# Two graph-attention layers: row factors stored by group, values on GpSimd, vectors loaded as rows, a shorter elu, lag 16

## The chip, the cores and the metric

The kernel runs on one core of a Trainium2 chip. The metric is the device time in microseconds of one execution, as the median of several runs. The core has TensorE (matrix products and turns, written PE in the profile), VectorE (DVE), ScalarE (ACT), GpSimd (POOL) and SyncE (SP, which here only issues DMAs). Each engine works through its own list in order; semaphores tie them together. ScalarE and SyncE issue DMAs, which 16 DMA engines carry out.

## The reference

Two attention layers over 4096 nodes with 128 features. `adj` is a 4096 x 4096 int32 matrix with about two ones in each row.

```python
def layer0(x, feat, adj, W, b, w1, b1, w2, b2):
    h = feat @ W.T + b
    logits = (h @ w1 + b1)[:, None] + (h @ w2 + b2)[None, :]
    bias = -1e9 * (1.0 - (adj > 0))
    return softmax(leaky_relu(logits, 0.01) + bias, axis=-1) @ x

def layer1(x, adj, W, a):
    h = x @ W
    e = leaky_relu((h @ a[:128])[:, None] + (h @ a[128:])[None, :], 0.2)
    return elu(softmax(where(adj > 0, e, -1e12), axis=1) @ h)

x = layernorm(x + layer0(x, ...))
x = layernorm(x + layer1(x, ...))
```

A row with no neighbour gets the mean of all rows. Each exponential of a leaky relu of a sum is written by the kernel as a maximum of products: a weight is `max(r_i, t_j) * mask`, with a row factor `r` for each receiving node and the factors `t` and `b` for each sending node; `b` is multiplied into the values.

## The kernel before

The 4096 receiving nodes are four groups of 1024 (two blocks of 512), the sending nodes 32 tiles of 128. Segments 0 to 3 are the groups in layer 0, segments 4 to 7 the same groups in layer 1. In a segment, TensorE multiplies each of the 32 value tiles with that tile's weights into two accumulators, one for each block (products, L985). VectorE makes the weights of a tile in one operation of 128 x 1024 (make_weights, L757): row factors from `r_rows`, `factor_t`, mask. It runs ahead of TensorE by a ring of 4 tiles; in segments 5 to 7 the ring is longer, as parts of `mask_t` are free.

**Masks.** `adj` is read once, in 64 chunks of 1 MB, two DMAs each, by SyncE into three slots (L318). ScalarE turns a chunk into bytes (make_mask, L470), TensorE turns it (turn_mask, L930), ScalarE copies it into `mask_t` (store_mask, L478), where it stays for layer 1. ScalarE's list is a loop over chunks n: store_mask(n), make_mask(n + 2), and then, by the place `at` of n in its group of 16, other work: keep_agg at 3 and 4 (L536, copies an accumulator), load_r at 5, normalise at 9 and 12 (L542), make_factors and load_resid at 13 and 15. TensorE turns two chunks for every four tiles, behind jt 1 and 3 of the four.

**Row factors.** r of layer 0 is made once, turned by TensorE and stored as 32 rows (store_r0, L504). r of layer 1 is made for each block of 512 nodes in make_factors (L556), as a column over the partitions, and stored from there through `r1_cols` (L563); from the second block on, ScalarE waits ahead of that DMA for the store before it. load_r reads 1024 factors back, broadcast to all partitions.

**Behind a segment.** TensorE turns the sums of a block (turn_agg, L997, layer 0, at jt 1 and 4 of the next segment; project_agg, L1008, layer 1). Layer 0: VectorE divides and adds (add_rows), takes the moments, GpSimd takes the root (L415), ScalarE normalises, VectorE makes the scores of layer 1 (score_rows, L814), GpSimd adds up the rows (L425). Layer 1: divide_rows, then elu_parts on ScalarE (relu of minus x at L630, relu of x at L634, one exponential at L637), GpSimd adds the residual (L430), VectorE joins them (L851). In the last segment block 14 (the first of the two) runs ahead of block 15 by LAG products (LAST_ORDER), so that its epilogue lies beside products.

**Start.** ScalarE loads `w0`, the vectors and the biases as columns or broadcasts (L446 to L450), SyncE one vector (L348) and the features (L350). VectorE makes the scores of 24 tiles (L660), TensorE those of 8. The maximum of the scores goes through TensorE (L946 to L950). VectorE makes three values (make_value, L701) and then in segment 0 one value behind each tile's weights. GpSimd meanwhile adds up x for the mean (L397 to L405).

## Time and profile before

| | |
|---|---|
| median of 3 runs | 549.83 us (548.94 to 550.22) |
| the profiled execution | 552.73 us, span 550.9 us |
| TensorE, weight load | 501.9 us (91%), 242.8 us (44%) |
| VectorE | 432.0 us (78%) |
| ScalarE | 238.5 us (43%) |
| GpSimd | 85.0 us (15%) |
| mean granted clock of TensorE | 0.974 |
| DMA | 85.48 MB, mean 155 GB/s |

The span runs from the first to the last instruction of the profiled execution. Busy time is summed for each engine; TensorE's weight load runs beside its matmuls. "L985" is a line of the kernel. A bracket `[1.47 <-DVE weights L757]` in a timeline says that the engine was idle for 1.47 us before this piece and what ended that. The granted clock 1.00 is TensorE's full clock (2.4 GHz), 0.50 its lower level (1.2 GHz).

### The profile page before, as it was taken

The page shows a single profiled execution, that of the slowest core. Times are in us where ns is not written, and L with a number is a line of the kernel's source. Part 1 is how long each engine was busy: PE and PEld are TensorE (multiplying, and loading weights), DVE is VectorE, ACT ScalarE, POOL GpSimd, SP SyncE. Part 2 cuts the span into 40 slices and gives each one's busy share as a digit, 9 for nine tenths or more (in the row PEclk, how much of TensorE's full clock was granted, in tenths as well). Part 3 has the DMA queues.
Part 4 walks back from the last instruction along what each step waited for, and adds up shares of the span by engine and source line. Part 5 has one row for each costly group of instructions (what it writes and reads, how often), then busy time and mean ns, then how long its engine had stood idle before and what let it go on. Part 6 is the DMA issues. An engine that isn't in the chain of part 4 may idle for free.

```text
span 550.9 us, 4943 instructions
## 1 busy us (share of the span) xinstructions
PE 501.9 (91%) x1427; PEld 242.8 (44%) x1427; DVE 432.0 (78%) x896; ACT 238.5 (43%) x422; POOL 85.0 (15%) x76
## 2 busy tenths in 40 slices
PE   6698899999976999939999998999999999999990
PEld 4344354554433444414444443444444444444440
DVE  4699986898834979618798799989997999799322
ACT  2776556677456577444763412102311231023133
POOL 0350010103000122001230033102110211021111
PEclk9999999999997999969999999999999999999995
DMA  7999879888789889888854300010120011001100
GB/s 246 383 387 372 281 240 319 269 287 287 150 198 305 268 305 222 193 224 297 266 186 99 36 19 19 1 39 1 38 76 0 2 39 38 0 1 38 39 19 19
DMA packets 49275, 85.48 MB, mean 155 GB/s; under 512 B 8257, under 2 KB 8673, under 8 KB 49249
## 3 DMA queue, kind: packets, MB, share of 16 engines
q1 hardware_dynamic: 39648, 76.56, 44.4%
q10 hardware_dynamic: 9600, 8.62, 5.4%
q8 instruction: 11, 0.18, 0.2%
q14 instruction: 16, 0.12, 0.1%
HBM read 80.94 MB, written 4.23 MB: 155 GB/s over the span
## 4 chain that ended last, share of the span: by engine, by line
PE 66%; DVE 10%; DMA 10%; ACT 7%; issue 3%; POOL 3%; ACTq 1%; POOLq 0%; SPq 0%; DVEq 0%
PE acc L985 59%; DMA adj_in<-in_adj_dram 6%; DVE weights L757 4%; DMA r_dram<-factor_r 4%; ACT mask L470 3%; PE turned L930 3%; PE misc L1008 1%; POOL x_sum L425 1%; DVE mask_t L660 1%; DVE agg L814 1%; DVE values L701 1%; ACT rows L542 1%; PE misc L997 1%; POOL rstd L415 1%; ACTq L528 1%
## 5 line engine op out<-in xcount | busy, mean ns | idle before, releaser
L985 PE MATMUL acc<-weights,values 128*128 128x512 f32 x752 | 342.5, 600 | 8.2 <-DVE weights L757 8.2
L757 DVE SCALAR_TENSOR_TENSOR weights<-r_rows,factor_t,mask_t 128x1024 f32<-128x1024 f32 x188 | 237.5, 1295 | 59.3 <-PE acc L985 40.3
L985 PEld LDWEIGHTS acc<-weights,values 128*128 128x128 f32 x752 | 138.6, 193 | 156.8 <-issue 143.7
L470 ACT ACTIVATE mask<-adj_in 128x1024 fp8e4<-128x1024 int32 x128 | 129.1, 1049 | 28.2 <-DMA adj_in<-in_adj_dram 28.1
L985 PE MATMUL acc<-mask_t,values 128*128 128x512 f32 x272 | 119.2, 592 | 0.0
L757 DVE SCALAR_TENSOR_TENSOR mask_t<-r_rows,factor_t,mask_t 128x1024 f32<-128x1024 f32 x68 | 88.5, 1353 | 3.9 <-PE acc L985 3.9
L985 PEld LDWEIGHTS acc<-mask_t,values 128*128 128x128 f32 x272 | 51.4, 190 | 63.1 <-issue 60.7
L478 ACT ACTIVATE mask_t<-turned 128x512 f32<-128x512 f32 x64 | 38.0, 594 | 77.9 <-PE turned L930 68.7
L415 POOL TENSOR_TENSOR rstd<-variance,half_neg 128x4 f32<-128x4 f32 x16 | 26.9, 1684 | 193.8 <-DVE variance L801 193.8
L930 PEld LDWEIGHTS turned<-ident,mask 128*128 128x128 f32 x256 | 32.6, 145 | 41.7 <-issue 30.8
L542 ACT ACTIVATE adj_in<-adj_in,shift_n,rstd 128x128 f32<-128x128 f32 x32 | 13.2, 482 | 76.3 <-DVE shift_n L805 76.3
L930 PE MATMUL turned<-ident,mask 128*128 128x128 f32 x256 | 40.0, 281 | 5.4 <-ACT mask L470 5.4
L425 POOL TENSOR_TENSOR x_sum<-x_sum,rows 128x128 f32<-128x128 f32 x31 | 25.6, 824 | 63.8 <-ACT rows L542 61.9
L430 POOL TENSOR_TENSOR adj_in<-adj_in 128x512 f32<-128x512 f32 x8 | 15.0, 1874 | 131.2 <-ACT adj_in L634 131.2
L536 ACT ACTIVATE agg<-acc 128x512 f32<-128x512 f32 x16 | 9.5, 592 | 59.0 <-PE acc L985 45.5
L542 ACT ACTIVATE rows<-rows,shift_n,rstd 128x128 f32<-128x128 f32 x32 | 13.1, 481 | 12.1 <-DVE shift_n L805 12.1
L814 DVE SCALAR_TENSOR_TENSOR agg<-rows,u_rows 128x128 f32<-128x128 f32 x64 | 17.2, 323 | 0.3
L701 DVE TENSOR_SCALAR values<-mask_t,factor_b 128x127 f32<-128x127 f32 x32 | 15.4, 488 | 2.3 <-ACT values L493 2.3
L630 ACT ACTIVATE adj_in<-adj_in,recip_neg 128x128 f32<-128x128 f32 x32 | 10.2, 390 | 16.0 <-DVE recip_neg L845 16.0
L997 PE MATMUL misc<-ident,agg 128*128 128x128 f32 x32 | 5.8, 313 | 11.7 <-ACT agg L536 11.7
L829 DVE TENSOR_SCALAR empty<-misc 128x2 f32<-128x2 f32 x16 | 1.8, 152 | 15.7 <-PE misc L1008 15.7
L401 POOL TENSOR_TENSOR mask_t<-mask_t 128x512 f32<-128x512 f32 x6 | 11.4, 1905 | 9.4 <-DMA mask_t<-in_x_dram 9.2
(123 smaller groups left out, 194.9 us busy)
## 6 DMA issues: line engine op xcount, KB each, us to landing
adj_in<-in_adj_dram SPq DMA_DIRECT2D x128, 512.0 KB, 5.3
mask_t<-in_L_gnn_inlayer_dram SPq DMA_DIRECT2D x8, 256.0 KB, 6.1
mask_t<-in_x_dram SPq DMA_DIRECT2D x4, 512.0 KB, 11.0
r_rows<-r_dram ACTq DMA_DIRECT2D x4, 512.0 KB, 3.9
rows<-in_x_dram ACTq DMA_DIRECT2D x8, 256.0 KB, 10.8
x_dram<-rows ACTq DMA_DIRECT2D x8, 256.0 KB, 3.4
adj_in<-x_dram SPq DMA_DIRECT2D x8, 256.0 KB, 2.7
out_dram<-adj_in ACTq DMA_DIRECT2D x8, 256.0 KB, 2.0
```

Source lines behind the costliest of these rows:

```text
L401: G.tensor_tensor(x_parts, x_parts, lanes[:, 2 * k + u], ALU.add).then_inc(x_sum_step, 1)
L415: G.tensor_tensor(rstd[:, :], variance[:, :], half_neg[:, :], ALU.pow).then_inc(rstd_made, 1)
L425: G.tensor_tensor(x1_sum[:, :], x1_sum[:, :], rows[e % 2][:, s, :], ALU.add).then_inc(sum_added, 1)
L430: G.tensor_tensor(relu_pos[f % 2], relu_pos[f % 2], flat(rows1[f % 2][:, :, :]), ALU.add).then_inc(resid_added, 1)
L470: A.activation(mask[:, n % 2, h * 2 * BLOCK:(h + 1) * 2 * BLOCK], flat(adj_in[:, n % SLOTS, 2 * h:2 * h + 2, :]), ACT.Relu, scale=BIG, sat ...
L478: A.activation(mask_t[:, g, q, u * BLOCK:(u + 1) * BLOCK], turned[n % 2][:, :], ACT.Copy).then_inc(mask_stored, 1)
L542: ins = A.activation(tiles[:, s, :], tiles[:, s, :], ACT.Identity, bias=shift_n[:, s:s + 1], scale=rstd[:, s:s + 1])
L701: V.tensor_scalar(values[:, t, 1:D], x_in[:, t, 1:D], x_in[:, t, 0:1], factor_b[0][:, t:t + 1], ALU.subtract, ALU.mult).then_inc(values_re ...
L757: V.scalar_tensor_tensor(place_of(n), r_rows[:, seg % 2, :], factor_t[layer][:, jt:jt + 1], mask_bytes(g, q, k, 0, GROUP), ALU.max, ALU.mu ...
L814: ins = V.scalar_tensor_tensor(agg[:, s * D:(s + 1) * D], rows[e % 2][:, s, :], 1.0, u1_rows[:, k, :], ALU.mult, ALU.mult, accum_out=score ...
L930: ins = turn(turned[n % 2][:, k * P:(k + 1) * P], words[:, k, :], ident[:, :])
L985: ins = mm(acc[seg % 2][b][:, :], values[:, jt, :], place_of(n)[:, b * BLOCK:(b + 1) * BLOCK], start=jt == 0, stop=jt == TILES - 1)
```

## The change

- **Row factors of layer 1.** make_factors no longer stores. `factor_r1` holds all columns. At jt 30 of segments 1 to 4 TensorE turns the eight columns of one group (turn_r1) into `misc[1]`; ScalarE copies them to `r1_tiles` (8 x 128) and stores them with one DMA (store_r1): at `at` 2 of groups 2 and 3, behind the first six make_values1, and behind the last. turn_agg of the second block of segments 2 to 4, and the first project_agg, wait for that copy.
- **Values of layer 0.** VectorE makes values 0 to 7, GpSimd 8 to 31, ahead of its sum of x.
- **Small vectors.** `w0_1`, `w0_2` and `b0` are loaded as three rows of one tile and turned by TensorE first of all; the two biases are single words that a second matmul adds; `a1` is two rows, turned beside `w1`; the first row of `w1` is broadcast by a matmul.
- **Elu.** relu(x) and exp(x) are taken from the raw sums, and min(exp(x), 1) is added in place of exp(-relu(-x)) - 1. The constant 1 falls out in the norm that follows. One pass of relu and `recip_neg` go; the exponential becomes four operations.
- **LAG** is 16, not 14.

```diff
-    LAG = 14
+    LAG = 16
+        VECTOR_VALUES = 8
-        r1_cols = r_dram[1].rearrange("(b k p) -> b p k", p=P, k=K)
+        r1_v = r_dram[1].rearrange("(g t p) -> g t p", p=P, t=GROUP // P)
-                sp.wait_ge(r_stored[1], 16 * (2 * g + 2))
+                sp.wait_ge(r_stored[1], 16 * (g + 1))
-            sp.dma_start(w_pair[:, 1:2], w0_2.rearrange("(h o) -> h o", o=1)).then_inc(w0_loaded, 16)
...
+            for t in range(VECTOR_VALUES, TILES):
+                if t == VECTOR_VALUES:
+                    pool.wait_ge(factors_made, 3)
+                if t % 8 == 0:
+                    pool.wait_ge(x_loaded[t // 8], 16)
+                G.tensor_scalar(values[:, t, 1:D], x_in[:, t, 1:D], x_in[:, t, 0:1], factor_b[0][:, t:t + 1],
+                                ALU.subtract, ALU.mult).then_inc(values_by_pool, 1)
...
-            act.dma_start(w_pair[:, 0:1], w0_1.rearrange("(h o) -> h o", o=1)).then_inc(w0_loaded, 16)
-            act.dma_start(b_col[:, :], b0.rearrange("(h o) -> h o", o=1)).then_inc(biases_loaded, 16)
-            act.dma_start(b_pair[:, 0:1], b0_1.partition_broadcast(P)).then_inc(biases_loaded, 16)
-            act.dma_start(b_pair[:, 1:2], b0_2.partition_broadcast(P)).then_inc(biases_loaded, 16)
+            for k, vec in enumerate((w0_1, w0_2, b0)):
+                act.dma_start(vec_rows[k:k + 1, :], vec.rearrange("(o h) -> o h", o=1)).then_inc(vec_loaded, 16)
+            for k, one in enumerate((b0_1, b0_2)):
+                act.dma_start(b_two[:, k:k + 1], one.rearrange("(o h) -> o h", o=1)).then_inc(biases_loaded, 16)
...
-                if e >= 1:
-                    act.wait_ge(r_stored[1], 16 * e)
-                act.wait_ge(factors1_made, e + 1)
-                with nc.allow_non_contiguous_dma(reason="512 words, once for each block"):
-                    act.dma_start(r1_cols[e], factor_r[1][:, t]).then_inc(r_stored[1], 16)
+            def store_r1(g):
+                act.wait_ge(r1_turned, g + 1)
+                if g >= 1:
+                    act.wait_ge(r_stored[1], 16 * g)
+                A.activation(r1_tiles[:, :], misc[1][0:GROUP // P, 0:P], ACT.Copy).then_inc(r1_kept, 1)
+                act.wait_ge(r1_kept, g + 1)
+                act.dma_start(r1_v[g], r1_tiles[:, :]).then_inc(r_stored[1], 16)
...
+                if g >= 2 and at == 2:
+                    store_r1(g - 2)
...
             for b in range(BLOCKS - 2):
                 make_values1(b)
+            store_r1(GROUPS - 2)
...
             A.activation(sum_wide, misc[0][:, 0:D], ACT.Copy).then_inc(sum_wide_kept, 1)
+            store_r1(GROUPS - 1)
...
-                    ins = A.activation(relu_neg[par][:, piece], raw[par][:, piece], ACT.Relu, scale=recip_neg[:, s:s + 1])
-                ins.then_inc(relu_neg_made, 1)
+                    ins = A.activation(relu_pos[par][:, piece], raw[par][:, piece], ACT.Relu, scale=recip[:, s:s + 1])
+                ins.then_inc(relu_pos_made, 1)
                 for s in range(K):
                     piece = slice(s * D, (s + 1) * D)
-                    ins = A.activation(relu_pos[par][:, piece], raw[par][:, piece], ACT.Relu, scale=recip[:, s:s + 1])
-                ins.then_inc(relu_pos_made, 1)
-                act.wait_ge(relu_neg_made, f + 1)
-                A.activation(relu_neg[par], relu_neg[par], ACT.Exp, scale=-1.0).then_inc(elu_exp_made, 1)
+                    ins = A.activation(elu_exp[par][:, piece], raw[par][:, piece], ACT.Exp, scale=recip[:, s:s + 1])
+                ins.then_inc(elu_exp_made, 1)
...
-                V.scalar_tensor_tensor(flat(rows1[par][:, :, :]), relu_neg[par], -1.0, relu_pos[par], ALU.add, ALU.add).then_inc(y_made, 1)
+                V.scalar_tensor_tensor(flat(rows1[par][:, :, :]), elu_exp[par], 1.0, relu_pos[par], ALU.min, ALU.add).then_inc(y_made, 1)
...
-                if jt + 3 < TILES:
+                if jt + 3 < VECTOR_VALUES:
                     make_value(jt + 3)
...
             pe.wait_ge(const_ready, CONSTS)
+            pe.wait_ge(vec_loaded, 16 * 3)
+            turn(misc[0][:, 2 * P:2 * P + 3], vec_rows, ident[0:3, 0:3]).then_inc(vec_turned, 1)
             turn_features(0)
...
-                if seg == 0:
+                if seg == 0 and jt < VECTOR_VALUES:
                     pe.wait_ge(values_ready, jt + 1)
+                elif seg == 0:
+                    pe.wait_ge(values_by_pool, jt - VECTOR_VALUES + 1)
...
+            def turn_r1(g):
+                pe.wait_ge(factors1_made, 2 * g + 2)
+                pe.wait_ge(num_made, 2 * g + 2)
+                turn(misc[1][0:GROUP // P, 0:P], factor_r1[:, g * GROUP // P:(g + 1) * GROUP // P], ident[:, :]).then_inc(r1_turned, 1)
...
+                if e >= 3 and e % 2 == 1:
+                    pe.wait_ge(r1_kept, e // 2)
...
                 if e == BLOCKS:
+                    pe.wait_ge(r1_kept, GROUPS)
...
+                        if jt == 30:
+                            turn_r1(seg - 1)
```

## Rows read from the trace of the kernel before

**Rows 1.** The page: busy time, its share of the span, and instructions.

```profile
PE 501.9 (91%) x1427; PEld 242.8 (44%) x1427; DVE 432.0 (78%) x896; ACT 238.5 (43%) x422; POOL 85.0 (15%) x76
```

**Rows 2.** Windows: length; busy PE, PEld, DVE, ACT, POOL; granted clock, DMA share, GB/s.

```profile
95.00:134.50 39.50, 39.00 (x125) 19.33 (x125) 32.67 (x81) 28.28 (x39) 5.38 (x7) 1.00 0.86 283
134.50:172.30 37.80, 29.30 (x93) 14.43 (x92) 22.14 (x32) 20.41 (x30) 3.84 (x4) 0.94 0.84 206
209.20:246.40 37.20, 28.92 (x94) 14.65 (x92) 22.23 (x32) 20.43 (x30) 3.88 (x4) 0.90 0.86 206
423.00:480.00 57.00, 57.00 (x146) 26.26 (x145) 53.41 (x81) 10.42 (x28) 8.13 (x4) 1.00 0.06 19
```

**Rows 3.** Timeline of the start: start, duration, engine, line, operation [idle before, releaser].

```profile
2.15 0.45 ACTq L449 DMA_DIRECT2D b_pair<-in_L_gnn_b_dram  x1
...
5.12 0.36 DVE L653 COPY mask_t<-w_pair 128x128 f32<-128x128 f32 x2 [5.12 <-DMA w_pair<-in_L_gnn_w_dram]
```

**Rows 4.** DMA issues: issuer, count, size of each, median us to landing.

```profile
r_dram<-factor_r ACTq DMA_DIRECT2D x8, 2.0 KB, 11.2
...
w_pair<-in_L_gnn_w_dram SPq DMA_DIRECT2D x1, 0.5 KB, 1.9
...
b_col<-in_L_gnn_b_dram ACTq DMA_DIRECT2D x1, 0.5 KB, 4.8
```

**Rows 5.** Timeline of ScalarE near 150 us, then two windows of 4 us.

```profile
149.50 2.26 ACTq L528 DMA_DIRECT2D rows<-in_x_dram  x1
...
151.80 0.60 ACT L478 ACTIVATE mask_t<-turned 128x512 f32<-128x512 f32 x1 [6.06 <-issue]
...
142.00:146.00 4.00, 4.00 (x14) 1.98 (x13) 3.44 (x3) 3.05 (x6) 0.00 (x0) 1.00 0.63 44
...
240.00:244.00 4.00, 0.00 (x0) 0.00 (x0) 0.36 (x1) 1.39 (x2) 0.00 (x0) 0.50 0.97 316
```

**Rows 6.** The chain in order of time; the last row is of the timeline.

```profile
94.55 3.44 PE acc L985 x8
...
98.42 0.44 PE misc L997 x4
...
171.18 1.12 PE misc L997 x4
...
245.26 1.12 PE misc L997 x4
...
309.01 0.60 PE L997 MATMUL misc<-ident,agg 128*128 128x128 f32 x4
```

**Rows 7.** Timeline of ScalarE at the end of segment 0.

```profile
94.36 0.60 ACT L478 ACTIVATE mask_t<-turned 128x512 f32<-128x512 f32 x1 [1.39 <-PE turned L930]
```

**Rows 8.** Segment 0's timeline; then lines L701, L425: ns min/median/max, first and last start.

```profile
23.61 4.37 POOL L401 TENSOR_TENSOR mask_t<-mask_t 128x512 f32<-128x512 f32 x2 [3.46 <-DMA mask_t<-in_x_dram]
...
30.79 1.94 DVE L757 SCALAR_TENSOR_TENSOR weights<-r_rows,factor_t,mask_t 128x1024 f32<-128x1024 f32 x1 [1.28 <-ACT mask_t L478]
...
44.03 3.67 PE L985 MATMUL acc<-weights,values 128*128 128x512 f32 x8 [1.47 <-DVE weights L757]
...
L701 DVE TENSOR_SCALAR values<-mask_t,factor_b x32: 334/340/1293, 20.9 to 81.9; 128x127 f32<-128x127 f32 x32
...
L425 POOL TENSOR_TENSOR x_sum<-x_sum,rows x31: 452/598/1508, 123.8 to 345.6; 128x128 f32<-128x128 f32 x31
```

**Rows 9.** Timeline of the tail: last weights, last products, block 15's epilogue.

```profile
510.85 3.67 DVE L757 SCALAR_TENSOR_TENSOR weights<-r_rows,factor_t,mask_t 128x1024 f32<-128x1024 f32 x3
...
531.29 3.60 PE L985 MATMUL acc<-weights,values 128*128 128x512 f32 x8
...
535.38 0.60 ACT L536 ACTIVATE agg<-acc 128x512 f32<-128x512 f32 x1 [0.47 <-ACT adj_in L542]
...
539.07 1.28 ACT L630 ACTIVATE adj_in<-adj_in,recip_neg 128x128 f32<-128x128 f32 x4 [3.09 <-DVE recip_neg L845]
...
541.65 1.26 POOL L430 TENSOR_TENSOR adj_in<-adj_in 128x512 f32<-128x512 f32 x1 [8.62 <-ACT adj_in L634]
```

More of the change, by code:

```diff
@@ L90, in gat_resnorm_pair_kernel @@
         u1_rows = sb("u1_rows", [P, 2, D])
-        score = [sb(f"score{k}", [P, TILES, 2]) for k in range(2)]
+        score1 = sb("score1", [P, TILES, 2])
         factor_b = [sb(f"factor_b{k}", [P, TILES]) for k in range(2)]
         factor_t = [sb(f"factor_t{k}", [P, TILES]) for k in range(2)]
-        factor_r = [sb(f"factor_r{k}", [P, TILES]) for k in range(2)]
-        negated = sb("negated", [P, TILES])
+        factor_r1 = sb("factor_r1", [P, TILES])
+        r1_tiles = sb("r1_tiles", [GROUP // P, P])
         extremes = sb("extremes", [P, 2])
@@ L116, in gat_resnorm_pair_kernel @@
         recip = sb("recip", [P, K])
-        recip_neg = sb("recip_neg", [P, K])
         stats = sb("stats", [P, K, 6])
@@ L139, in small @@
             return early(2)[:, (12 + k) * P:(12 + k + n) * P]
-        w0_sb, w1_sb, w1_first, w1_t, b_wide, u1_wide, ones, x_sum, product = [small(k) for k in range(9)]
+        w0_sb, w1_sb, w1_t, b_wide, u1_wide, ones, x_sum, product = [small(k) for k in range(8)]
         u0_rows = small(9, 2)
@@ L146, in gat_resnorm_pair_kernel @@
         x_parts = small(16, 4)
+        vec_rows = small(20)[0:3, :]
+        a_rows = small(21)[0:2, :]
+        b_two = small(22)[0:1, 0:2]
+        score0 = small(23)[:, 0:2 * TILES].rearrange("p (t k) -> p t k", k=2)
+        factor_r0 = small(24)[:, 0:TILES]
+        negated = small(25)[:, 0:TILES]
         terms = small(28, 24)
@@ L209, in gat_resnorm_pair_kernel @@
         r_tiles_kept = sem("r_tiles_kept")
+        r1_turned = sem("r1_turned")
+        r1_kept = sem("r1_kept")
         values_ready = sem("values_ready")
+        values_by_pool = sem("values_by_pool")
         x_sum_step = sem("x_sum_step")
@@ L376, in _ @@
             sp.wait_ge(r_stored[0], 16)
-            sp.wait_ge(r_stored[1], 16 * BLOCKS)
+            sp.wait_ge(r_stored[1], 16 * GROUPS)
             for k in range(2):
@@ L459, in _ @@
             act.dma_start(w1_sb, w1).then_inc(w1_loaded, 16)
-            act.dma_start(w1_first, w1[0, :].partition_broadcast(P)).then_inc(w1_loaded, 16)
-            for k in range(2):
-                act.dma_start(a_pair[:, k:k + 1], a1[k * D:(k + 1) * D, :]).then_inc(w1_loaded, 16)
+            act.dma_start(a_rows, a1.rearrange("(k h) o -> k (h o)", k=2)).then_inc(w1_loaded, 16)
             def make_mask(n):
@@ L517, in load_r @@
                 else:
-                    act.wait_ge(r_stored[1], 16 * 2)
+                    act.wait_ge(r_stored[1], 16)
                 act.dma_start(r_rows[:, seg % 2, :],
@@ L842, in divide_rows @@
                 dve.wait_ge(den_made, e + 1)
[L843 to L845 removed]
+                V.reciprocal(recip[:, :], den[:, :]).then_inc(recip_made, 1)
             def sum_elu(f):
@@ L947, in _ @@
             pe.wait_ge(b_wide_made, 1)
-            mm(misc[1][:, 404:406], b_wide, w_pair[:, :], start=True, stop=True).then_inc(ext_turned, 1)
+            mm(misc[1][:, 404:406], b_wide, w_cols[:, 0:2], start=True, stop=False)
+            pe.wait_ge(biases_loaded, 16 * 2)
+            mm(misc[1][:, 404:406], ones[0:1, :], b_two, start=False, stop=True).then_inc(ext_turned, 1)
             pe.wait_ge(ext_diag_made, 1)
@@ L956, in turn_r0 @@
                 pe.wait_ge(r_factors_made, 1)
-                turn(misc[1][0:TILES, 0:P], factor_r[0][:, :], ident[:, :]).then_inc(r_turned, 1)
+                turn(misc[1][0:TILES, 0:P], factor_r0, ident[:, :]).then_inc(r_turned, 1)
             def turn_w1():
-                pe.wait_ge(w1_loaded, 16 * 4)
-                turn(misc[0][:, 0:P], w1_sb, ident[:, :]).then_inc(w1t_done, 1)
+                pe.wait_ge(w1_loaded, 16 * 2)
+                turn(misc[0][:, 0:P], w1_sb, ident[:, :])
+                mm(misc[0][:, 3 * P:4 * P], ones[0:1, :], w1_sb[0:1, :], start=True, stop=True)
+                turn(misc[0][:, P:P + 2], a_rows, ident[0:2, 0:2]).then_inc(w1t_done, 1)
             def make_u1():
```

70 lines of the change are left out of this document (31 added, 39 removed).

## The prediction

> **What bounds the kernel now.** I read the page first: TensorE is busy for 91% of the span [rows 1], so it is the bound except where it has holes. The windows by stage say where these are. From 423 to 480 us 57.00 us hold 57.00 us of TensorE work, so nothing done to the other engines can gain anything there. Two windows differ: 134.5 to 172.3 us has 29.30 busy of 37.80, and 209.2 to 246.4 us has 28.92 of 37.20, where the window ahead of them has 39.00 of 39.50 [rows 2]. The rest lies in the start, in short waits of segment 0, and behind the last product, which ends at 534.9 us [rows 9].
>
> The two holes have one cause. In make_factors ScalarE stores the row factors one word at a time. Such a DMA carries 2 KB and needs 11.2 us to land [rows 4], and the second make_factors of a segment waits at r_stored for the first one's store. The timeline shows ScalarE behind it: an input load whose issue takes 2.26 us, and the next mask stored at 151.80 us, after 6.06 us of idleness [rows 5]. Meanwhile the DMA engines are busy and move next to nothing: a share of 0.63 with 44 GB/s at 142 to 146 us [rows 5], where the undisturbed window moves 283 GB/s at 0.86 [rows 2]. So adjacency chunks come late too, ScalarE's masks with them, and TensorE meets that some 10 us later, as an agg that isn't there. After such a wait the granted clock is down at 0.50 (240 to 244 us, TensorE idle throughout) [rows 5], and four turns that take 0.44 us take 1.12 [rows 6].
>
> **Segments 1 to 3, the main term.** I measure a segment from one turn_agg of an even block to the next: 98.42 to 171.18 is 72.8 us, on to 245.26 is 74.1 us, on to 309.01 is 63.8 us [rows 6]. The work in one is 32 tiles at 1.72 us (3.44 for two) = 55.0; 16 mask turns, four turns each like a turn_agg, at 0.44 us = 7.0; two turn_agg = 0.9 [rows 6]; and the idle 0.50 us of the undisturbed window [rows 2], which stays: 63.4. Segment 3 has 12 mask turns left, so 61.7.
> The change stores a group's factors once, as eight rows of 128 words, after TensorE has turned them. The long landing, the wait for it and the small packets go. Added on TensorE: one turn for each group, between 0.11 (a quarter of 0.44) and 0.28 us (a quarter of 1.12) [rows 6]; I take 0.15. Added on ScalarE, one iteration ahead of keep_agg: a copy of 128 columns, below the 0.60 us of one of 512 [rows 7], and a DMA issue of some 0.4 us. What hides them is the 1.39 us that ScalarE idles there, ahead of the store at 94.36 us [rows 7]: its wait for the turn at jt 30 ends one tile and one turn (1.9 us) after the mask turn that it has just answered with store_mask and make_mask, which take longer than that. If the cover failed, up to 1.0 us a segment would land on the path. Queued behind the new wait on ScalarE are store_mask and keep_agg, for which TensorE waits; behind the new waits on TensorE (turn_r1 for factors1_made, turn_agg for r1_kept) are all products. But a group's last factors follow the chunk that TensorE turns at jt 23, and it asks for them at jt 30, seven tiles or 12 us later. I cost these waits at nothing.
> Segment 1 goes from 72.8 to 63.6, a gain of 9.2; segment 2 from 74.1 to 63.6, 10.5; segment 3 from 63.8 to 61.9, 1.9 (it is only rid of the low clock at its start). Together 21.6. What is late next is the counted 0.50 us. SyncE's load_r, whose wait changes its count, serves segments 5 to 7 and has tens of microseconds in hand. Segment 4 gets one turn more: 0.15 lost.
>
> **Start, small vectors.** VectorE has both broadcasts done at 5.48 us, having waited for the column vectors [rows 3]. The change puts a wait for three row DMAs, and a turn, ahead of everything on TensorE, and a copy on VectorE ahead of the broadcasts. No such row DMA is in the trace; the nearest are the vectors of the same bytes, 1.9 us from issue on SyncE's queue and 4.8 us for b_col on ScalarE's [rows 4]. The third takes the place of the DMA issued at 2.15 us [rows 3], so it lands at 4.1 to 6.9 us; then come turn, copy and broadcasts, an estimated 0.9 us from the 0.36 us of the two broadcasts. Against 5.48 us that is from 0.5 us earlier to 2.3 later. I take a landing at 4.4 us, near the lower end, because b_col's queue was filled by packets of one word that now go: 0.2 us gained. The extra matmul for the biases (0.1 to 0.3 us) stands against three small VectorE operations that go; I count nothing.
>
> **Segment 0, values by GpSimd.** VectorE makes a value in 0.34 us alone and up to 1.29 us beside GpSimd [rows 8]; 24 of 32 move. It limits the start of the segment: TensorE waits 1.47 us for it at 44.03 us, at tile 8 [rows 8]. Until then it loses values 8 to 10, so 1.0 to 3.9 us, and the 1.47 should go. The cost is SBUF time shared with GpSimd. Beside 128x512 additions a value was stretched by 0.95 us and one weights operation, at 30.79 us, took 1.94 us [rows 8], some 0.65 more than its like. A value is a quarter of such an addition, so some 0.24 us for each: about what the additions cost VectorE in these 20 us now, and they move behind 45 us, where it has room. I take 1.3 gained, range 0 to 1.6. The Trainium skill speaks against this edit: "GPSIMD Engine Reference", Performance versus the Vector engine, keeps elementwise work on VectorE, as GpSimd is about twice as slow, and its Key points name contention with VectorE operations of two SBUF inputs, as the weights operation is. By that rule the edit would gain nothing, 1.3 us less than I sum; the row at 30.79 us agrees with the contention.
> GpSimd's price of a value has no row. Nearest are its 128x128 additions, 0.45 to 1.51 us [rows 8]; I take 1.0, as two scalars are read as well. It starts on tile 8 when the second part of x is there, 23.6 us [rows 8], and must be done by tile 31, which begins near 92.8 us (94.55 less one tile, [rows 6]). 24 at 1.0 end at 48 us, 24 at 1.51 at 60: hidden. The sum of x follows, three times the 4.37 us of two additions [rows 8], and is asked for near 94 us: hidden too.
>
> **Elu, and lag 16.** In segments 4 to 7 nothing is gained, TensorE being full. In the tail the chain of block 15 runs keep_agg 535.38, divide, negative relu 539.07, positive relu, GpSimd's addition 541.65, normalise [rows 9]. The negative relu (1.18 us up to the next, its 1.28 less the overlap) and recip_neg (0.2 us, a small VectorE operation) go: 1.4 us. The exponential, now four operations like the relus, takes about 1.2 us beside GpSimd's 1.26 [rows 9], level with it. Block 14's epilogue shortens by the same and starts 1.72 us earlier (two more block products behind it). keep_agg(15) now starts at 535.38 though the last product ends at 534.89, as ScalarE was normalising block 14 [rows 9]; with 3.1 us in hand it follows 0.2 us behind the product: 0.3 gained. Lag 16 draws block 0's last tile forward by 1.7 us, near 519.4 us; VectorE has its last weights at 514.5 [rows 9]: covered. Tail: 1.7 gained (1.2 to 2.0).
>
> **Sum.** 21.6 - 0.15 + 0.2 + 1.3 + 1.7 = 24.7 us (24.65). Against the profiled execution, 552.73 us (a span of 550.9 and 1.8 around it), this gives 528.1. The median of the runs is 2.9 us lower, 549.83, and the same step gives 525.1 us.
>
> **Rivals.** (a) The holes stay in part: chunk traffic at a share of 0.86 has little slack, and two input loads with slow issues stay at the same place. For it speaks the issue of 2.26 us [rows 5]; against it, the end of segment 0, with two such loads and no hole (TensorE goes on at 94.55, [rows 6]), and the 316 GB/s reached at 240 to 244 us [rows 5]. Half of the two holes gives 525.1 + 9.9 = 535. (b) Start and values go wrong mildly: the rows land at 6.9 us (2.5 us against my value) and VectorE gains nothing (1.3): 529. (c) Slower than before: GpSimd's operation with two pointer operands is far dearer than any row. TensorE begins to starve in segment 0 when a value takes over (92.8 - 23.6)/24 = 2.9 us, and the gain is eaten at 2.9 + 24.7/24 = 3.9 us; at 4.5 us the time is 525.1 + 24 x 1.6 = 563. Only a large fixed cost could do it, since additions on four times the data take 2.2 us. (d) The new store doesn't end the long landing, its eight rows sitting behind queued chunks: nobody waits for it within 10 us, so the time is the forecast's, and its chance is in it.
>
> **Chances.** Forecast 0.70 (522 to 528), (a) 0.14 (528 to 538), (b) 0.11, better than 522 0.02, (c) 0.03. Faster by over 0.2% (about what a measurement of this kernel can tell from no change) 0.96, same 0.01, slower 0.03. Range 521 to 533: it leaves out the worse half of (a), (c), and little else.
>
> **What would show it.** Right: even turn_agg 63 to 64 us apart in segments 1 and 2; no long idle time of ScalarE ahead of a mask store near make_factors; no window with a DMA share over 0.5 and under 150 GB/s ahead of 250 us; no wait of 1.47 us at tile 8; from the last product to the end 1.7 us less. Wrong: TensorE waiting for GpSimd's values, holes at the same segment ends, or broadcasts done later than 5.48 us.

## The result, and the profile after

The changed kernel takes 530.96 us (median of 4 runs, 530.68 to 531.15); the kernel before, on the same chip beside it, 550.03 us (548.94 to 551.53). The ratio is 0.9651 (95%: 0.9627 to 0.9675): faster by 19.07 us. The forecast was 525.1 us in a range of 521 to 533. The profiled execution took 530.68 us, 22.05 us less than the profiled one of before (552.73).

The page of the changed kernel: its span, busy times and DMA packets.

```profile
span 528.9 us, 4946 instructions
...
PE 499.9 (95%) x1437; PEld 243.2 (46%) x1437; DVE 424.0 (80%) x863; ACT 234.3 (44%) x418; POOL 120.5 (23%) x100
...
DMA packets 43977, 85.43 MB, mean 162 GB/s; under 512 B 3049, under 2 KB 3374, under 8 KB 43950
```

TensorE does the same work in 22 us less span [rows 1]. Its two holes are gone, and so is the stretch in which the DMA engines were busy and moved next to nothing. The windows of [rows 2] and [rows 5] again (length; busy PE, PEld, DVE, ACT, POOL; granted clock, DMA share, GB/s):

```profile
95.00:134.50 39.50, 38.98 (x129) 19.73 (x128) 32.58 (x80) 27.92 (x38) 5.31 (x6) 1.00 0.85 285
134.50:172.30 37.80, 37.80 (x126) 19.09 (x125) 29.70 (x52) 25.96 (x40) 3.94 (x4) 1.00 0.87 296
...
142.00:146.00 4.00, 4.00 (x14) 2.04 (x13) 3.67 (x4) 2.62 (x4) 0.00 (x0) 1.00 0.91 305
...
209.20:246.40 37.20, 37.20 (x122) 18.60 (x121) 28.64 (x49) 25.11 (x35) 1.99 (x1) 1.00 0.85 283
```

The chain in order of time gives the stages: the first product, the turn_agg of each even block [rows 6], and the first project_agg.

```profile
24.09 3.75 PE acc L1006 x4
...
99.58 0.44 PE misc L1025 x4
...
163.31 0.44 PE misc L1025 x4
...
227.19 0.44 PE misc L1025 x4
...
288.88 0.44 PE misc L1025 x4
...
347.08 0.89 PE misc L1037 x8
```

Segments 1 to 3 take 63.7, 63.9 and 61.7 us, where [rows 6] had 72.8, 74.1 and 63.8. Against the profile of before the 22.0 us are made up like this (us; minus is a loss):

| part | forecast | in the profiles |
|---|---|---|
| start, to the first product (23.14 before, 24.09 after) | +0.2 | -0.95 |
| segment 0, first product to turn_agg (75.28, 75.49) | +1.3 | -0.2 |
| segments 1 to 3 (210.6, 189.3) | +21.6 | +21.3 |
| segment 4 (58.25, 58.20) | -0.15 | +0.05 |
| from there to the last product (167.63 both) | 0 | 0 |
| tail (16.0, 14.2) | +1.7 | +1.8 |
| sum | 24.65 | 22.0 |

**The new store is hidden.** ScalarE's timeline near the first store_r1: the copy, the DMA, and the next mask, which still waits for TensorE.

```profile
157.87 0.25 ACT L575 ACTIVATE r_tiles<-misc 8x128 f32<-8x128 f32 x1
158.15 0.30 ACTq L577 DMA_DIRECT2D r_dram<-r_tiles  x1
159.47 0.60 ACT L489 ACTIVATE mask_t<-turned 128x512 f32<-128x512 f32 x1 [1.35 <-PE turned L942]
```

0.6 us of work lies in an idle stretch like the 1.39 us of [rows 7], and 1.0 us is left behind it: from the end of the DMA issue at 158.45 us to 159.47 us. The idle times in brackets, this 1.35 us too, count a DMA issue as idle.

**The start.** First the timeline around the vector rows, then, from the chain, the new bias matmul (L965) and the one behind it (L967).

```profile
5.26 0.23 PE L947 MATMUL misc<-ident,mask_t 3*128 3x3 f32 x1 [5.26 <-DMA mask_t<-in_L_gnn_b_dram]
...
5.53 0.16 DVE L668 COPY w_cols<-misc 128x3 f32<-128x3 f32 x1 [5.53 <-PE misc L947]
5.72 0.36 DVE L671 COPY mask_t<-w_cols 128x128 f32<-128x128 f32 x2
```

```profile
14.80 0.53 PE misc L965 x2
16.13 0.58 PE misc L967 x2
```

The rows are there at 5.1 us, not at 4.4, and the broadcasts are done at 6.08 us instead of 5.48 [rows 3]. VectorE's 48 score operations then begin at 8.31 us (7.93 before). The bias matmul makes the path 0.53 us longer. It has only one row of weights, but in the timeline it is as long as its neighbour L963 with 128 rows:

```profile
14.25 0.56 PE L963 MATMUL misc<-w_cols,mask_t 128*128 128x2 f32 x2
14.73 0.58 PE L965 MATMUL misc<-mask_t 1*128 1x2 f32 x2
```

**Segment 0.** What TensorE waits for, in total us, times and longest; its turn of the row factors; a window behind it; and the source view of GpSimd's values (ns min/median/max, first and last start).

```profile
PE acc L1006 <- DVE weights L771: 6.9, 5, 3.7
...
PE misc L974 <- ACT mask_t L511: 2.7, 1, 2.7
```

```profile
65.89 0.29 PE L974 MATMUL misc<-ident,mask_t 128*32 128x128 f32 x1 [2.69 <-ACT mask_t L511]
```

```profile
66.00:70.00 4.00, 4.00 (x7) 1.70 (x7) 0.73 (x1) 0.27 (x1) 3.70 (x4) 0.57 0.77 261
```

```profile
L402 POOL TENSOR_SCALAR values<-mask_t,factor_b x24: 811/1495/2931, 21.9 to 56.3; 128x127 f32<-128x127 f32 x24
```

The wait at tile 8 [rows 8] is gone: of the 6.9 us for VectorE 3.67 lie ahead of the first product, 1.57 at the start of layer 1 and the rest at segment ends, and in segment 0 nothing waits from the second product to 62 us. But turn_w1 has one more matmul, over a single row (K=1; L979, 0.48 us, of which 0.41 lie on the chain), and behind the idle 2.69 us ahead of turn_r0 the granted clock is 0.57, so that eight matmuls which take 3.44 us at full clock take 5.18 (chain, at 66.18). Before, the wait was as long, and the window from 66 to 70 us had a granted clock of 1.00. In sum TensorE idles 2.7 us in this segment, where it idled 4.5 us, and is busy for 72.8 us, where it was for 70.8. GpSimd's values take 1.48 us on average, not the 1.0 assumed; they begin no later than 56.3 us, and nobody waits for them.

**The tail** answers to [rows 9]: ScalarE is idle for 3.10 us before it keeps the last product, 2.7 of them behind its last DMA issue, and one relu is gone.

```profile
514.74 0.60 ACT L547 ACTIVATE agg<-acc 128x512 f32<-128x512 f32 x1 [3.10 <-PE acc L1006]
518.23 1.28 ACT L648 ACTIVATE adj_in<-adj_in,recip 128x128 f32<-128x128 f32 x4 [2.89 <-DVE recip L857]
519.41 1.26 ACT L652 ACTIVATE adj_in<-adj_in,recip 128x128 f32<-128x128 f32 x4
```

### The profile page after: what moved, and what is told of

Read it like the earlier page. It is cut to its first block, busy times and chain, and to the rows that moved or that the text cites. A ratio compares the mean times of both kernels' runs of the same rounds, so it can differ in the third digit from the quotient of the medians.

```text
span 528.9 us, 4946 instructions
## 1 busy us (share of the span) xinstructions
PE 499.9 (95%) x1437; PEld 243.2 (46%) x1437; DVE 424.0 (80%) x863; ACT 234.3 (44%) x418; POOL 120.5 (23%) x100
## 3 DMA queue, kind: packets, MB, share of 16 engines
q10 hardware_dynamic: 4446, 8.56, 4.6%
## 4 chain that ended last, share of the span: by engine, by line
PE 83%; DVE 8%; ACT 3%; POOL 2%; issue 2%; DMA 1%; ACTq 0%; POOLq 0%; DVEq 0%
PE acc L1006 75%; PE turned L942 5%; DVE weights L771 4%; ACT mask L481 2%; PE misc L1037 1%; POOL x_sum L438 1%; DVE mask_t L678 1%; DVE agg L828 1%; ACT rows L553 1%; DMA mask_t<-in_L_gnn_b_dram 1%; PE misc L1025 1%; POOL rstd L428 1%; DVE rows L785 0%; DVE rows L793 0%; PE acc L968 0%
## 5 line engine op out<-in xcount | busy, mean ns | idle before, releaser
L771 DVE SCALAR_TENSOR_TENSOR weights<-r_rows,factor_t,mask_t 128x1024 f32<-128x1024 f32 x188 | 239.9, 1307 | 45.3 <-PE acc L1006 41.7
L402 POOL TENSOR_SCALAR values<-mask_t,factor_b 128x127 f32<-128x127 f32 x24 | 35.2, 1478 | 20.2 <-ACT values L504 20.2
L648 ACT ACTIVATE adj_in<-adj_in,recip 128x128 f32<-128x128 f32 x32 | 10.2, 390 | 14.0 <-DVE recip L857 14.0
L819 DVE SCALAR_TENSOR_TENSOR shift_n<-mean_twice,rstd 128x4 f32<-128x4 f32 x16 | 2.5, 158 | 10.8 <-POOL rstd L428 10.8
L567 ACT ACTIVATE factor_r<-score,bound_t 128x4 f32<-128x4 f32 x8 | 2.3, 288 | 19.9 <-DVE agg L828 19.9
```

The lines of the kernel that those rows point to most:

```text
L402: G.tensor_scalar(values[:, t, 1:D], x_in[:, t, 1:D], x_in[:, t, 0:1], factor_b[0][:, t:t + 1], ALU.subtract, ALU.mult).then_inc(values_by ...
L648: ins = A.activation(relu_pos[par][:, piece], raw[par][:, piece], ACT.Relu, scale=recip[:, s:s + 1])
L771: V.scalar_tensor_tensor(place_of(n), r_rows[:, seg % 2, :], factor_t[layer][:, jt:jt + 1], mask_bytes(g, q, k, 0, GROUP), ALU.max, ALU.mu ...
```

## Experiments

Three groups of four kernels ran, each on one chip with runs of the kernel before among them: its medians were 550.80, 552.16 and 548.50 us. The changed kernel was not in these groups; 530.96 us is from its own runs, so a difference of about 1 us from it in the medians shows little, and the traces have to carry it.

### Which part of the change is worth what

**One part alone: the row store in the kernel before.** make_factors' store goes; turn_r1 and store_r1 come, as in the changed kernel. Everything else is as before (some small vectors lie in other places of SBUF).

```diff
-                if e >= 1:
-                    act.wait_ge(r_stored[1], 16 * e)
-                act.wait_ge(factors1_made, e + 1)
-                with nc.allow_non_contiguous_dma(reason="512 words, once for each block"):
-                    act.dma_start(r1_cols[e], factor_r[1][:, t]).then_inc(r_stored[1], 16)
+            def store_r1(g):
...
+                        if jt == 30:
+                            turn_r1(seg - 1)
```

> The kernel before with the row store alone (one turn and one store of eight rows for each group; three small tiles moved to make room). Theory: this is the whole of segments 1 to 3, turn_agg of even blocks 63 to 64 us apart in segments 1 and 2 and about 62 in segment 3, a span of 550.9 - 21.3 = 529.6 us in a profile; in the medians only 19.1 us came in all, of which start and segment 0 cost about 1.1 and the tail gives 1.8, so 18.4 here: 531.6 us. Rival: the profiled execution of before was typical and the other edits cost more in unprofiled runs than their rows say, then the row store alone gives its 21.3 us in the median too: 528.7 us.

Measured 533.07 us (532.05 to 533.30), ratio 0.9687 (0.9662 to 0.9712) beside 550.80: 17.7 us of gain from this part alone. turn_agg of the even blocks stands at 99.17, 162.89 and 288.44 us, within 0.5 us of the changed kernel. The group of products still waits for VectorE as before the change:

```profile
L997 PE MATMUL acc<-weights,values 128*128 128x512 f32 x752 | 340.4, 596 | 8.3 <-DVE weights L769 8.3
```

These are 8.3 us against 6.9 in the changed kernel; the 1.4 between them is about the wait at tile 8, which is still there at 44.78 us (1.46 us, 1.47 before). So the row store doesn't touch it.

**Values of layer 0 by VectorE again**, in the changed kernel.

```diff
-        VECTOR_VALUES = 8
+        VECTOR_VALUES = TILES
```

> The changed kernel with all 32 values made by VectorE again, GpSimd's sum of x back at its early place. By the prediction's step this costs 1.3 us (TensorE waits 1.47 us for VectorE near tile 8 again): 532.3 us. Rival one: the values on GpSimd brought nothing that stays, as segment 0 had the same length in both profiles: within 0.5 us of 531.0. Rival two: freeing GpSimd and the shared access to SBUF is worth more than the values cost: 530 us or less.

532.91 us (530.55 to 534.12), ratio 0.9678 (0.9651 to 0.9704): 1.95 us above the changed kernel, with runs that scatter over 3.6 us. The wait at tile 8 comes back in part: 0.41 us at 41.64 us. Most of the loss is at a place that I hadn't looked at. GpSimd, free of values, adds up the second part of x as soon as it has landed, at 21.62 us, just as VectorE makes the first three values:

```profile
21.56 3.01 DVE L715 TENSOR_SCALAR values<-mask_t,factor_b 128x127 f32<-128x127 f32 x3 [2.27 <-ACT values L504]
```

Three values take 3.01 us, not 3 x 0.34, and the first product begins at 25.90 us, not 24.09. In the kernel before that addition began at 23.61 us [rows 8], behind these values; so the values on GpSimd avoid a collision here that the kernel before doesn't have. The Trainium skill, in "GPSIMD Engine Reference", Key points, has the two engines share SBUF interfaces and contend when VectorE runs in a two-port mode or reads two SBUF inputs; which of these a value is the trace doesn't say, but its row, beside GpSimd's addition, agrees with the contention. By the same page elementwise work belongs on VectorE; here the measurement decides for GpSimd, since its 1.48 us for a value is beside the path and VectorE's 3.01 us are on it.

**Vectors and biases as before**: columns and broadcasts by DMA; no turn of the vector rows, no bias matmul.

```diff
-            turn(misc[0][:, 2 * P:2 * P + 3], vec_rows, ident[0:3, 0:3]).then_inc(vec_turned, 1)
...
-            mm(misc[1][:, 404:406], b_wide, w_cols[:, 0:2], start=True, stop=False)
-            pe.wait_ge(biases_loaded, 16 * 2)
-            mm(misc[1][:, 404:406], ones[0:1, :], b_two, start=False, stop=True).then_inc(ext_turned, 1)
+            mm(misc[1][:, 404:406], b_wide, w_cols[:, 0:2], start=True, stop=True).then_inc(ext_turned, 1)
```

> The changed kernel with the small vectors and biases of layer 0 loaded as before (columns and broadcasts, no first turn, no second matmul for the biases). Theory: the rows cost 0.4 us up to the first broadcasts and the bias matmul 0.5 us ahead of the reduction over the extremes, so the first product comes at 23.1 to 23.3 us in place of 24.09, and the time is 530.0. Rival: the first product comes no earlier, because it is the chunk loads that set it: 531.0.

529.56 us (528.08 to 530.49), ratio 0.959 (0.956 to 0.962): 1.4 us below the changed kernel. Its chain:

```profile
14.13 0.37 PE misc L966
14.51 0.36 PE misc L968 x2
...
15.64 0.58 PE misc L970 x2
```

From the turn of the extremes to the first product it needs 9.41 us (14.13 to 23.54), the changed kernel 10.01 (14.08 to 24.09): the bias matmul costs 0.5 to 0.6 us. The rows' lateness doesn't show in this trace, because VectorE waits 0.43 us for a load of the features at 9.22 us. It shows in the trace of a_best below, which has the same loads as here: the scores begin at 7.95 us and the first product at 23.13, so the two together cost 0.96 us. What more there is in the 1.4 us lies in segment 0 (74.75 us, not 75.49), where this edit changes nothing; why it is shorter isn't shown. So this part of the change is a loss, of about 1 us.

**The elu of before.**

```diff
-                    ins = A.activation(elu_exp[par][:, piece], raw[par][:, piece], ACT.Exp, scale=recip[:, s:s + 1])
-                ins.then_inc(elu_exp_made, 1)
+                    ins = A.activation(elu_exp[par][:, piece], raw[par][:, piece], ACT.Relu, scale=recip_neg[:, s:s + 1])
+                ins.then_inc(relu_neg_made, 1)
...
+                A.activation(elu_exp[par], elu_exp[par], ACT.Exp, scale=-1.0).then_inc(elu_exp_made, 1)
```

> The changed kernel with the elu of before (relu of minus x, relu of x, one exponential; one more reciprocal step). Theory: the tail after the last product is 1.4 us longer, as block 15's epilogue has 1.2 us of relu and 0.2 of VectorE more; block 14's is longer too but stays in hand with lag 16: 532.4 us. Rival: the four exponentials hold up the join as long as the relu did, and nothing changes: 531.0.

531.52 us (530.99 to 532.44), ratio 0.9632 (0.9603 to 0.9661): 0.56 us above the changed kernel, where 1.4 were expected. The tail of its profile, from the last product at 514.11 us to the span's 529.7, is 15.6 us against 14.2, so the 1.4 us are in the tail; its profile reached the last product 0.6 us earlier, which the edit can't cause. The two medians come from different groups, beside 552.16 and 550.03 us for the kernel before, and such a comparison doesn't resolve 0.8 us.

**LAG 14.** One number: `LAG = 14`.

> The changed kernel with LAG 14. Theory: with the shorter elu ScalarE has block 14 behind it about 1.0 us before the last product even at lag 14 (it was 0.4 us late before, less 1.4), so the larger lag gives nothing of its own: 531.0, within 0.3. Rival: each block product of lag counts, 1.7 us for two, and block 15 waits again: 531.7 us or more.

530.61 us (530.15 to 531.01), ratio 0.9614 (0.9584 to 0.9645): no dearer than 16. keep_agg(15) starts at 514.23 us, 1.40 us after the end of ScalarE's normalising and 1.0 us after its last DMA issue. With the shorter elu a lag of 14 is enough. But with the elu of before and a lag of 16 (a_old_elu) ScalarE is ready ahead of the last product too, by 1.74 us counted from the normalising. So either edit alone brings the 0.3 us that the forecast gave to the two together, and the second adds nothing to it.

**turn_r0 two tiles later.** In the changed kernel TensorE idles 2.69 us ahead of it, and I wanted the price of that and of the low clock behind it.

```diff
-                        if jt == 17:
+                        if jt == 19:
                             turn_r0()
```

> The changed kernel with one number altered: TensorE turns the row factors of layer 0 at jt 19 in place of jt 17. In the changed kernel it waits 2.69 us there for ScalarE's exponential and then runs eight products in 5.2 us for 3.4 at a granted clock of 0.57. Theory: both go, 4.5 us, 526.5 us. Rival: ScalarE now waits in store_r0 for two tiles (3.4 us or more), its masks come late, and TensorE waits for them in place of the exponential: 529 to 531 us.

526.24 us (525.46 to 526.96), ratio 0.9561 (0.9538 to 0.9584): 4.7 us below the changed kernel. The wait for L511 is gone, and segment 0 takes 71.1 us, not 75.5:

```profile
23.91 3.75 PE acc L1006 x4
...
95.05 0.44 PE misc L1025 x4
```

These are the 2.69 us, the 1.74 us of the slow eight matmuls, and nothing new that is late. The kernel before has the same 2.69 us of waiting there.

### What made the two holes: the wait, or the packets

The forecast said that "the two holes have one cause", and named two things in it: ScalarE's wait at r_stored, and a store word by word. These runs take them apart.

**The kernel before, without the wait.** Every block has a semaphore of its own, so ScalarE never waits for an earlier store; the word by word stores stay.

```diff
-                if e >= 1:
-                    act.wait_ge(r_stored[1], 16 * e)
...
-                    act.dma_start(r1_cols[e], factor_r[1][:, t]).then_inc(r_stored[1], 16)
+                    act.dma_start(r1_cols[e], factor_r[1][:, t]).then_inc(r1_stored[e], 16)
```

> The kernel before, factors still stored word by word, but each block's store has a semaphore of its own, so ScalarE no longer waits for the store before it. Theory A, the wait is the cause: both holes close, 531 to 534 us. Theory B, the small packets clog the DMA engines by themselves: each store still holds the queues for some 8 us at 100 GB/s where 283 are needed, 1.4 MB short, about 5 us of chunk traffic, part of it covered by the three slots; holes of 2 to 5 us stay in segments 1 and 2, windows with a DMA share of 0.6 and under 150 GB/s are still there, 536 to 543 us.

549.83 us (546.27 to 554.24), ratio 0.9988 (0.9961 to 1.0015): no gain that shows, and at most some 2 us. ScalarE's timeline, a window, and the group of turn_agg with its idle time:

```profile
147.45 0.38 ACTq L565 DMA_DIRECT2D r_dram<-factor_r  x1
147.94 4.21 ACTq L532 DMA_DIRECT2D rows<-in_x_dram  x1
152.20 0.60 ACT L481 ACTIVATE mask_t<-turned 128x512 f32<-128x512 f32 x1 [4.78 <-PE turned L932]
```

```profile
146.00:150.00 4.00, 4.00 (x14) 2.00 (x13) 2.61 (x3) 1.42 (x4) 0.00 (x0) 1.00 0.60 96
```

```profile
L999 PE MATMUL misc<-ident,agg 128*128 128x128 f32 x32 | 5.8, 313 | 11.6 <-ACT agg L540 11.6
```

The wait is gone, but the next DMA that ScalarE issues takes 4.21 us to issue, so ScalarE is late all the same. The rival that the late issue does the harm isn't excluded by this run; the next four are for that.

**A wait without packets, first attempt.** In the changed kernel the second make_factors of a group stores 8 rows to a spare place and waits for them.

```diff
+                if e % 2 == 1:
+                    act.dma_start(r_dram[2, 0:GROUP].rearrange("(t p) -> t p", p=P), ident[0:GROUP // P, :]).then_inc(spare_stored, 16)
+                    act.wait_ge(spare_stored, 16 * (e // 2 + 1))
```

> The changed kernel, but the second make_factors of each segment issues a spare DMA of eight rows of 128 words (4 KB, to DRAM that nobody reads) and ScalarE waits until it has landed, some 3.4 us, at the place and of the length of the wait of before (3.3 us). Theory after b_nowait, it was the small packets: the wait alone is within what the two chunks of prefetch forgive, no hole opens in segments 1 and 2, 531 to 532 us. Rival, the wait by itself opens holes: 5 us or more in each of segments 1 and 2, 540 us or more.

530.25 us (529.93 to 531.46), ratio 0.961 (0.9575 to 0.9645). Inconclusive: the DMA depended on nothing, ScalarE's queue issued it at 143.47 us, ahead of the exponentials at 145.54, and it had nearly landed when the wait came (the next load was issued at 146.34). Nothing had been waited for.

**A wait without packets, for real.** The same, with `act.wait_ge(factors1_made, e + 1)` ahead of the spare DMA.

> As a_wait, but the spare DMA of eight rows is issued only behind the exponentials of make_factors. In a_wait ScalarE's issue ran ahead of them, so the landing lay beside make_mask and ScalarE waited for nothing; now it waits about 2.5 to 3.4 us in segments 1 to 3, as it did before the change. Theory: the wait alone opens no hole, as masks are two chunks ahead: at most 1 us in all, 531 to 532 us. Rival: with a real wait the holes come back in part, 535 us or more.

530.87 us (529.83 to 531.90), ratio 0.9686 (0.9651 to 0.9721) beside 548.50: no change against 530.96. ScalarE's timeline, then the window of the first hole:

```profile
146.10 0.29 ACTq L573 DMA_DIRECT2D r_dram<-ident  x1
149.81 0.34 ACTq L540 DMA_DIRECT2D rows<-in_x_dram  x1
150.20 0.60 ACT L490 ACTIVATE mask_t<-turned 128x512 f32<-128x512 f32 x1 [4.12 <-DMA r_dram<-ident]
150.69 1.99 ACT L482 ACTIVATE mask<-adj_in 128x1024 fp8e4<-128x1024 int32 x2
152.59 0.59 ACT L490 ACTIVATE mask_t<-turned 128x512 f32<-128x512 f32 x1
```

```profile
134.50:172.30 37.80, 37.80 (x126) 19.14 (x125) 29.57 (x57) 25.74 (x39) 4.16 (x5) 1.00 0.88 298
```

ScalarE waits some 3.4 us (149.81 less the end of the issue at 146.39) and stands idle for 4.12 us ahead of a mask store; TensorE stays full. ScalarE catches up, one mask behind the other, because the chunks that it needs already lie in SBUF: it waits for none of them.

**Packets without a wait.** In the changed kernel ScalarE stores each block's factors once more, word by word, into a spare row. No engine waits for these DMAs before the very end.

```diff
+                act.wait_ge(factors1_made, e + 1)
+                with nc.allow_non_contiguous_dma(reason="512 words, once for each block"):
+                    act.dma_start(r_dram[2].rearrange("(b k p) -> b p k", p=P, k=K)[e], factor_r1[:, t]).then_inc(spare_stored[e], 16)
```

> The changed kernel, row stores kept, and in addition each make_factors stores its 512 factors word by word to DRAM that nobody reads; only SyncE waits for these, at the very end. Theory: the packets alone bring both holes back, TensorE stops at the ends of segments 1 and 2, 545 to 550 us. Rival: the row store was the gain because of who waits for what, and 4096 packets that nobody waits for cost less than 3 us: 531 to 534 us.

547.44 us (546.10 to 549.11), ratio 0.999 (0.9967 to 1.0013) beside 548.50: eight spare DMAs of 2 KB give back 16.5 of the 19 us. Both holes are there again, and so is the starved window. It is the stores of segments 1 and 2 that do it: in segment 3, where the chunk loads have ended (a DMA share of 0.19 at 284 to 288 us), TensorE has no hole behind the stores at 283.82 and 289.67 us.

```profile
142.00:146.00 4.00, 4.00 (x14) 1.99 (x13) 3.43 (x3) 3.05 (x6) 0.00 (x0) 1.00 0.86 70
...
216.00:220.00 4.00, 4.00 (x14) 1.94 (x13) 3.30 (x3) 2.48 (x6) 0.00 (x0) 1.00 0.73 26
```

```profile
L1031 PE MATMUL misc<-ident,agg 128*128 128x128 f32 x32 | 5.8, 313 | 10.6 <-ACT agg L550 10.6
```

ScalarE's own next DMA is held up here too (3.10 us to issue in the first hole, 5.20 in the second), which leaves its queue as a suspect.

**The same words from GpSimd's queue**, which ScalarE has no part in.

```diff
+                        with nc.allow_non_contiguous_dma(reason="512 words, once for each block"):
+                            G.dma_start(r_dram[2].rearrange("(b k p) -> b p k", p=P, k=K)[b],
+                                        factor_r1[:, K * b:K * b + K]).then_inc(spare_stored[b], 16)
```

> As a_words, but the word-wise stores are issued by GpSimd, both of a segment one behind the other, so ScalarE's input loads aren't queued behind them. Theory A: the DMA engines themselves are held up, adjacency chunks come late as before, and holes of several us stay: 540 us or more. Theory B: what hurt was ScalarE's own queue, an input load whose issue took 4.21 us behind the words in b_nowait while no mask was made: then the holes are gone, 531 to 534 us.

546.97 us (544.46 to 548.60), ratio 0.9969 (0.9941 to 0.9996): the same loss. ScalarE's issues are short now, and it waits for a chunk instead:

```profile
143.18 0.34 ACTq L548 DMA_DIRECT2D rows<-in_x_dram  x1
...
161.17 1.06 ACT L490 ACTIVATE mask<-adj_in 128x1024 fp8e4<-128x1024 int32 x1 [5.98 <-DMA adj_in<-in_adj_dram]
```

```profile
142.00:146.00 4.00, 4.00 (x13) 1.91 (x12) 3.52 (x3) 3.05 (x6) 0.00 (x0) 1.00 1.07 80
```

So neither the wait nor the issuing queue makes the holes. In the worst 4 us of each of these two runs the 16 DMA engines move 26 and 80 GB/s at a share of 0.73 and 1.07, where the changed kernel moves 264 and 305 in the same windows. A chunk that ScalarE could use from 155 us on comes at 161. The number of packets that the trace counts doesn't go with the harm: ScalarE's queue (q10) has 8670 packets in a_words and 4446 in the changed kernel, 528 more for each store of words, while the eight stores from GpSimd's queue are these:

```profile
q0 software_dynamic: 256, 0.02, 0.1%
```

That is 32 packets of 64 bytes for a store. Whether each stands for several words sent one by one isn't in the trace; what the two runs share is the 512 scattered words. The Trainium skill has both halves: "DMA: Bandwidth & Descriptors", Rules for kernel authors, says that a last dimension which isn't contiguous becomes one descriptor for each element, and the section Issuing engines are not separate DMA queues says that the DMAs of all issuers share the same 16 engines. The 528 packets for a store of 512 words on ScalarE's queue agree with the first, the 32 on GpSimd's don't show it. The run of the GpSimd queue agrees with the second (546.97 us against 547.44 from ScalarE's). Why a word costs a DMA engine so long isn't in the trace, and I leave it open.

### A version that is faster than both

The changed kernel with what the experiments favour: vectors and biases as before, turn_r0 at jt 19, and the first row of `w1` by a broadcast DMA instead of the K=1 matmul.

```diff
-                mm(misc[0][:, 3 * P:4 * P], ones[0:1, :], w1_sb[0:1, :], start=True, stop=True)
+            act.dma_start(w1_first, w1[0, :].partition_broadcast(P)).then_inc(w1_loaded, 16)
...
-                        if jt == 17:
+                        if jt == 19:
```

> The changed kernel with its three costs taken out: the turn of layer 0's row factors at jt 19 (4.7 us in a_late_r0), vectors and biases loaded as before (1.4 us in a_old_start), and the first row of w1 by a broadcast DMA in place of a matmul of 0.41 us. Theory: they lie one behind another on TensorE's path and add up: 531.0 - 4.7 - 1.4 - 0.4 = 524.5 us. Rival: with TensorE full in segment 0 VectorE or the chunk loads (388 GB/s up to 50 us) become the bound there and 1 to 2 us come back: 526 us, no better than a_late_r0.

525.31 us (525.10 to 525.74), ratio 0.9585 (0.9557 to 0.9614) beside 548.50: 5.7 us below the changed kernel, 0.9 below turn_r0's place alone, where 1.7 had been expected of the other two edits (526.24 less 524.5). The two ran in different groups, and medians alone don't resolve the 0.9; the profiles have a span of 523.2 us here and 524.3 there. The chain shows a limit that the changed kernel doesn't meet: the start of segment 0 now waits for a chunk of adjacency, which costs TensorE 0.80 us at 34.03 us (the kernel before had 0.35 there).

```profile
22.21 1.06 ACT mask L487
...
23.28 9.62 DMA adj_in<-in_adj_dram
...
32.92 1.06 ACT mask L487
```

```profile
26.00:30.00 4.00, 4.00 (x16) 2.03 (x15) 1.60 (x3) 3.75 (x5) 4.00 (x5) 0.94 1.05 387
```

The DMA engines are full there (1.05, 387 GB/s), so an earlier first product meets a chunk that can't come sooner.

## Why the prediction was right or wrong

- **Sign and range: right; the forecast's own interval: missed.** 530.96 lies in 521 to 533, but above the 522 to 528 of the forecast, where the room was given to rival (a). (a)'s mechanism didn't happen: both windows are full. So that the range holds the result is luck in part: the room above 528 was kept for holes that stay, and other things filled it. Rival (b) had the right two places, start and segment 0, which make up 2.65 of the 5.9 us by which the forecast was low, though by other steps than it named.
- **Segments 1 to 3: right.** 21.6 summed, 21.3 in the profiles. The bound from the undisturbed window, one turn for each group (0.15 us taken, 0.11 on the chain at 157.17 us) and the free copy on ScalarE held, with 1.0 us of cover left.
- **From the profile to the median: wrong, and the largest miss, 2.9 us.** The step was that "the same step" of 24.65 us gives 525.1 from 549.83. But the part that goes is a part that varies. The kernel before ran from 545.23 to 554.98 us over all groups and over up to 6.0 us within one; the changed kernel stayed within 0.5 us, with its profile (530.68) 0.3 us below its median. The profiled execution of before lay 2.9 us above its median, and the changed kernel has no such excess to keep. That the excess lay in the holes I infer from two sizes: segments 1 to 3 gained 21.3 us in the profiles, while the row store alone gains 17.7 us in medians. The scatter points the same way without proving it: the other three kernels with holes run over 3.0 to 8.0 us, the kernels without them over 0.5 to 3.6.
- **The start: wrong by 1.15 us.** Two terms: the rows landed at 5.1 us, not at 4.4 near the lower end (0.4 us late at VectorE's first score operation, where 0.2 of gain was summed; the reason given for 4.4, that the packets of one word leave the queue, didn't bring them earlier), and the bias matmul was counted at nothing against "three small VectorE operations", though those weren't on the path and the matmul is: 0.53 to 0.6 us, above the 0.1 to 0.3 given for it.
- **Segment 0: wrong by 1.5 us, for a gain that was real.** The 1.47 us at tile 8 went as forecast; b_rowstore keeps it, the changed kernel doesn't have it. What took it back stood in no term: the K=1 matmul in turn_w1 (0.41 us on the chain), listed in the change and never priced, and 1.7 us of low clock behind an idle stretch that I had in the trace and took as constant. That clock is no property of the change: the eight matmuls behind the idle 2.7 us take 4.86 to 5.18 us in all nine traces of the changed kernel and its variants with turn_r0 at jt 17, and 4.94 in the kernel before without the wait; they take 3.49 only in the kernel before and in b_rowstore. So the profiled execution of before was one of the two exceptions, and why isn't shown.
- **GpSimd's value: mis-sized, without effect.** 1.48 us against 1.0, with single ones up to 2.93; on average far below the 2.9 us from which it would starve TensorE. Rival (c) is out.
- **The tail: right**, 1.8 against 1.7, though the lag adds nothing once the elu is shorter.
- **The cause: named too widely.** ScalarE's wait at r_stored stood beside the small packets as one cause. The sum was right because the edit removes both. Taking away the wait alone gains nothing (0.9988), putting one back costs nothing (530.87 us), and the stores of single words alone bring both holes back (547.44 and 546.97 us).

## What to carry to other kernels

A store of single words can be dear for everybody who uses the DMA engines in the next 10 us, not only for whoever waits for it. Here it was so where the DMA share was 0.85, and not where the chunk loads had ended; turning the data and storing whole rows cost next to nothing. When an edit removes a wait and a transfer, test each alone before naming the cause. And when most of the gain is a stall, size the stall in the median run, not in the profiled one, and price each tiny matmul on the start's path by the nearest tiny matmul in the trace (here 0.5 us), not by its size.

## What was new about the hardware here

- 512 words of 4 bytes in one DMA take about 11 us to land and while such stores run beside the chunk loads the 16 DMA engines move 26 to 96 GB/s in the worst 4 us instead of some 300, at a busy share of 0.60 to 1.07 (the kernel before, b_nowait, a_words, a_words_pool).
- The DMA that ScalarE issues behind the second of two such stores takes 3.10 to 5.20 us to issue in b_nowait and a_words, against 0.34 us; behind the first store it takes 0.44 us. With the words on GpSimd's queue ScalarE's issue is short (0.34 us) and the data late.
- A wait of 3.4 us on ScalarE, which is busy for 44% of the span, costs nothing here, as its input is prefetched.
- An fp32 matmul of two columns over a single row (L965) takes 0.58 us, as long as one of two columns over 128 rows (L963, 0.56 us), and makes the chain 0.53 us longer.
- Three VectorE values of 128 x 127, which take 0.34 us each alone, took 3.01 us beside GpSimd's 128 x 512 additions (a_vector_values).
